# Cross attention over queries: operand stacks read during the projection, products four slots behind the scores

## The diff under test

A new projection stage replaces the old one for this attention. It stores the query parts in an order from which a stack is read, stores the keys already repeated to the 96 rows, and issues the reads of the keys and of the first eight query stacks between its own stores, on the same queue; the stacks are allocated outside both stages. The weights' columns are reordered on the host. In the attention the order of the work in a slot changes on TensorE, ScalarE and VectorE, the first group of rest scores moves behind the first scores, and the loads of later stacks also wait for the rest scores.

```diff
+        @block.sync                                   # stage_project_stacks
+        def _(sp):
+            for j, job in enumerate(jobs):             # jobs 0, 1: keys; 2 to 9: queries
+                sp.wait_ge(split, j + 1)
+                if j < 2:
+                    for row, copies, part in STACK_RUNS:
...
+                        sp.dma_start(dst, src.broadcast_to([P, copies, B * SK])).then_inc(stored[j], 16)
+                else:
+                    sp.dma_start(job.stores[0], parts[:, j % NB, :, :]).then_inc(stored[j % NB], 16)
+                if j == 2:
+                    for blk in range(2):
+                        sp.wait_ge(stored[blk], 16 * len(STACK_RUNS))
+                        for b in range(B):
+                            sp.dma_start(X.k[0:PROD, b * HEADS + blk * 8:b * HEADS + blk * 8 + 8, 0:SK],
+                                         G.ks_dram[blk, :, :, b * SK:(b + 1) * SK]).then_inc(keys_in, 16)
+                if j == 4:
+                    sp.wait_ge(stored[2], 16)
+                    sp.wait_ge(stored[3], 16)
+                if 4 <= j < 8:
+                    for n in range(X.ring // 4 * (j - 4), X.ring // 4 * (j - 3)):
+                        X.load(sp, Slot(0, n, X.ring), G.qs_dram)
+            sp.wait_ge(keys_in, 16 * 2 * B)
...
         @block.sync                                   # stage_attention_over_queries
             def slot(s):
                 sp.wait_ge(score_made, s.times(1, 1))
-                load(s + RING)
-            load_batch_keys(sp, 0, k_stack, G.kx_dram, batch_in[0])
-            for n in range(GS):
-                load(slot0(n))
-            load_batch_keys(sp, 1, k_stack, G.kx_dram, batch_in[1])
-            for n in range(GS, RING):
-                load(slot0(n))
+                sp.wait_ge(rest_made, s.turn(1, 1, GS))
+                X.load(sp, s + RING, G.qs_dram)
...
         @block.tensor
             def slot(s):
-                if rest_now(s):
-                    rest_ready(s + 2)
...
+                if has(s, 4):
+                    products(s + -4)
+                if has(s, 5):
+                    turn(s + -5)
                 scores(s)
-                if rest_now(s):
-                    rest_scores(s + 2)
-                if not s.known() or s.c >= 2:
-                    products(s + -2)
-                if not s.known() or s.c >= 3:
-                    turn(s + -3)
+                if group_at(s):
+                    rest_scores(group_at(s))
...
         @block.scalar
             def slot(s):
+                if has(s, 3):
+                    read_out(s + -3)
                 exponentials(s)
-                if not s.known() or s.c >= 2:
-                    read_out(s + -2)
-                if rest_now(s):
-                    rest_exponentials(s + 2)
-            rest_exponentials(slot0(0))
+                if group_at(s):
+                    rest_exponentials(group_at(s))
...
         @block.vector
             def slot(s):
                 maximum(s)
-                if not s.known() or s.c >= 1:
+                if has(s, 1):
                     invert(s + -1)
-                if rest_now(s):
-                    rest_maximum(s + 2)
-                if rest_now(s + -1):
+                if has(s, 5):
+                    normalise(s + -5)
+                if group_at(s):
+                    rest_maximum(group_at(s))
...
                     rest_invert(s + 1)
-                if not s.known() or s.c >= 3:
-                    normalise(s + -3)
-            rest_maximum(slot0(0))
-            rest_invert(slot0(0))
```

More of the change, by code:

```diff
@@ L162, in split_products, with split_read @@
         mm.then_inc(made, 1)
-def split_read(act, jobs, ps, full, parts, made, read, split, stored, first=0, last=None):
+def split_read(act, jobs, ps, full, parts, made, read, split, stored, first=0, last=None, at=(0, 1, 2)):
     for j, job in list(enumerate(jobs))[first:last]:
@@ L172, in split_read @@
         c = job.cols
-        for out in (full[:, j % NB, 0:c], parts[:, j % NB, 0, 0:c]):
+        for out in (full[:, j % NB, 0:c], parts[:, j % NB, at[0], 0:c]):
             act.activation(out, ps[:, j % NB, 0:c], ACT.Identity, bias=job.bias if job.bias is not None else 0.0,
@@ L177, in split_read, with split_rest @@
         act.sem_inc(read, 1)
-def split_rest(dve, jobs, full, parts, read, rest, split):
+def split_rest(dve, jobs, full, parts, read, rest, split, at=(0, 1, 2)):
     for j, job in enumerate(jobs):
         c = job.cols
-        f, p1, p2, p3 = full[:, j % NB, 0:c], *(parts[:, j % NB, n, 0:c] for n in range(3))
+        f, p1, p2, p3 = full[:, j % NB, 0:c], *(parts[:, j % NB, n, 0:c] for n in at)
         dve.wait_ge(read, 3 * j + 3)
@@ L383, in _, with __init__, load, loaded @@
             split_store(sp, jobs, parts, split, stored)
+HIGH_LAST = (2, 1, 0)
+STACK_RUNS = [(0, 3, 0), (3 * DH, 2, 1), (5 * DH, 1, 2)]
+class Stacks:
+    def __init__(self, nc, st, tag, ring):
+        sem, sb, psum = makers(nc, st, tag)
+        self.ring = ring
+        self.q = sb("q_stack", [P, ring, S], BF16)
+        self.k = sb("k_stack", [P, SLOTS, SKP], BF16)
+        self.ready = [sem(f"stack{r}") for r in range(ring)]
+    def load(self, sp, n, dram):
+        r = n.ring(self.ring)
+        for row, copies, part in STACK_RUNS:
+            rows = copies * DH
+            sp.dma_start(self.q[row:row + rows, r, :],
+                         dram[n.turn(1, 0, 8), 3 * DH - rows:3 * DH, n.c % 8, :]).then_inc(self.ready[r], 16)
+    def loaded(self, n):
+        return self.ready[n.ring(self.ring)], n.turn(16 * len(STACK_RUNS), 16 * len(STACK_RUNS), self.ring)
@@ new lines, in stage_project_stacks, with _ @@
+def stage_project_stacks(nc, G, tag, X, mq, mk, mv, scale, bq, bk, bv_row, spread=False):
+    with ExitStack() as st:
+        sem, sb, psum = makers(nc, st, tag)
+        full = sb("split_full", [P, NB, CH], F32)
+        parts = sb("split_parts", [P, NB, 3, CH], BF16)
+        qb = sb("q_bias", [P, 2], F32)
+        ps = psum("ps_split", [P, NB, CH], F32)
+        ps_v = psum("ps_v", [P, 2, CH], F32)
+        made, read, rest, split = sem("made"), sem("read"), sem("rest"), sem("split")
+        stored = [sem(f"stored{r}") for r in range(NB)]
+        v_made, v_read, qb_made, ones = sem("v_made"), sem("v_read"), sem("qb_made"), sem("ones")
+        keys_in = sem("keys_in")
+        jobs = []
+        for blk in range(2):
+            cols = slice(blk * P, (blk + 1) * P)
+            jobs.append(Job([(G.wmat[:, mk, k, cols], G.ctxT[:, k, 0:B * SK]) for k in range(2)], B * SK, 1.0,
+                            None if bk is None else G.fvec[:, bk, blk:blk + 1], STACK_RUNS))
+        for b, blk, half in ((b, blk, half) for b in range(B) for blk in range(2) for half in range(2)):
+            cols, c = slice(blk * P, (blk + 1) * P), 2 * b + half
+            dst = G.qs_dram[2 * b + blk, :, :, half * CH:(half + 1) * CH].rearrange("(t d) h c -> (d h) t c", d=DH)
+            jobs.append(Job([(G.wmat[:, mq, k, cols], G.xT[:, k, c * CH:(c + 1) * CH]) for k in range(2)], CH, scale,
+                            None if bq is None else qb[:, blk:blk + 1], [dst]))
+        block = st.enter_context(nc.Block())
+        vt = [(b, kt, a, n) for b in range(B) for kt, (a, n) in enumerate(((0, P), (P, SK - P)))]
+        @block.tensor
+        def _(pe):
+            split_products(pe, jobs, ps, made, read)
+            for j, (b, kt, a, n) in enumerate(vt):
+                if j >= 2:
+                    pe.wait_ge(v_read, j - 1)
+                outs = [(c * 32, 32) for c in range(4)] if spread and kt == 1 else [(0, n)]
+                for p, w in outs:
+                    for k in range(2):
+                        mm = pe.matmul(ps_v[p:p + w, j % 2, 0:D], G.ctxT[:, k, b * SK + a:b * SK + a + w],
+                                       G.wmat[:, mv, k, :], start=(k == 0), stop=(k == 1))
+                mm.then_inc(v_made, 1)
+        @block.vector
+        def _(dve):
+            if bq is not None:
+                dve.tensor_scalar(qb[:], G.fvec[:, bq, :], scale, None, ALU.mult).then_inc(qb_made, 1)
+            dve.memset(X.k[0:PROD, :, SK:SKP], 0.0).then_inc(ones, 1)
+            if spread:
+                dve.memset(G.Vx[:, :, :, DH:DH + 1], 1.0).then_inc(ones, 1)
+                dve.memset(G.Vx_rest[:, :, DH:DH + 1], 1.0).then_inc(ones, 1)
+            split_rest(dve, jobs, full, parts, read, rest, split, HIGH_LAST)
+            for j, (b, kt, a, n) in enumerate(vt):
+                dve.wait_ge(v_made, j + 1)
+                if spread and kt == 1:
+                    n, out = P, G.Vx_rest[:, b * HEADS:(b + 1) * HEADS, 0:DH]
+                else:
+                    out = G.Vx[0:n, b * HEADS:(b + 1) * HEADS, kt, 0:DH]
+                src = ps_v[0:n, j % 2, 0:D].rearrange("p (h d) -> p h d", d=DH)
+                if bv_row is None:
+                    dve.tensor_copy(out, src).then_inc(v_read, 1)
+                else:
```

(149 more changed lines are left out.)

## The computation

```python
qh = (q @ Wq.T).reshape(Bq, Nq, Hh, Dh).transpose(0, 2, 1, 3)
kh = (k @ Wk.T).reshape(Bq, Lk, Hh, Dh).transpose(0, 2, 1, 3)
vh = (v @ Wv.T).reshape(Bq, Lk, Hh, Dh).transpose(0, 2, 1, 3)
attn = jnp.einsum('bhnc,bhlc->bhnl', qh * scale, kh)
attn = jax.nn.softmax(attn, axis=2)                       # over the 1,024 queries
attn = attn / jnp.sum(attn, axis=-1, keepdims=True)       # over the 154 keys
out = jnp.einsum('bhnl,bhlc->bhnc', attn, vh)
```

## The kernel as it stood

| | us |
|---|---|
| median of 3 runs | 1586.39 (1585.32 to 1589.55) |
| the profiled execution's own time / its span | 1590.92 / 1589.2 |
| granted TensorE clock, mean of the span | 0.886 of full speed |
| projection stage, first matmul to last VectorE instruction | 513.3 to 538.0 |
| attention over queries, first matmul to last VectorE instruction | 557.4 to 655.2 |
| PE / DVE / ACT / POOL busy, whole span | 80% / 66% / 54% / 19% |

### Profiler output for the unedited kernel

How to read it: one execution, slowest core, us unless ns; L and a number is a source line. 1 busy time by engine, 2 the same in 40 slices (tenths; PEclk the granted TensorE clock), 3 DMA queues, 4 the chain that set the end, 5 groups by cost and what they waited for, 6 DMA issues and landing times. The chain is left out here.

```text
span 1589.2 us, 26086 instructions
## 1 busy us (share of the span) xinstructions
PE 1267.1 (80%) x8221; PEld 702.0 (44%) x8221; DVE 1051.9 (66%) x2077; ACT 862.4 (54%) x1499; POOL 300.8 (19%) x445
## 2 busy tenths in 40 slices
PE   5679999999977467779999999889145588874885
PEld 1222233333324223558878787744034233353663
DVE  4588888888825457665575757537986577644547
ACT  3347788888864256566666666437403245542232
POOL 0003333332010011020111102035550100022400
PEclk9579999999987879979999999989667779985987
DMA  8523333332200521124434343200000511104001
GB/s 292 151 72 102 115 103 117 99 106 72 72 1 1 134 73 68 40 79 136 144 137 142 137 140 137 76 0 0 0 1 8 128 62 52 37 27 143 1 1 66
DMA packets 88220, 130.05 MB, mean 82 GB/s; under 512 B 25161, under 2 KB 54218, under 8 KB 87634
## 3 DMA queue, kind: packets, MB, share of 16 engines
q1 hardware_dynamic: 87762, 128.12, 25.5%
q0 software_dynamic: 384, 1.05, 0.2%
HBM read 109.55 MB, written 19.30 MB: 81 GB/s over the span
## 5 line engine op out<-in xcount | busy, mean ns | idle before, releaser
L795 DVE TENSOR_REDUCE a_neg_max<-a_ps_max 128x1 f32<-128x1024 f32 x256 | 312.3, 1224 | 45.1 <-PE a_ps_max L660 29.9
L752 ACT ACTIVATE AT<-a_ps_ring 128x512 f32<-128x512 f32 x512 | 277.9, 595 | 82.2 <-PE a_ps_ring L668 81.2
L1685 PE MATMUL f_ps_h<-f_h_hi,f_w_hi 128*128 128x512 f32 x640 | 252.2, 394 | 8.0 <-DVE f_w_lo L1676 2.9
L1685 PE MATMUL f_ps_h<-f_h_lo,f_w_hi 128*128 128x512 f32 x640 | 250.4, 391 | 0.0
L660 PE MATMUL a_ps_max<-a_k_pairs,a_q_pairs 64*128 64x512 bf16 x512 | 192.6, 396 | 15.4 <-DMA a_k_pairs<-k_parts 8.8
L703 PE MATMUL a_ps_out<-AT,a_values 128*32 128x256 f32 x2048 | 164.7, 393 | 4.8 <-ACT a_out_raw L769 3.9
L664 PE MATMUL a_ps_ring<-a_q_pairs,a_k_pairs 64*128 64x512 bf16 x512 | 162.1, 385 | 1.4 <-DMA a_q_rest<-a_max_rows 1.1
L668 PE MATMUL a_ps_ring<-a_q_rest,a_k_rest 34*128 34x512 bf16 x512 | 159.7, 381 | 0.0
L1685 PEld LDWEIGHTS f_ps_h<-f_h_hi,f_w_hi 128*128 128x128 f32 x640 | 120.9, 189 | 38.6 <-POOL f_h_lo L1816 5.5
L1676 DVE TENSOR_TENSOR f_w_lo<-w_raw,f_w_hi 128x1024 fp32r<-128x1024 f32 (+1 forms) x96 | 112.6, 1175 | 31.3 <-ACT f_w_hi L1671 31.2
L1685 PEld LDWEIGHTS f_ps_h<-f_h_lo,f_w_hi 128*128 128x128 f32 x640 | 121.0, 189 | 24.7
(11 more groups left out here) (340 smaller groups left out, 2323.5 us busy)
## 6 DMA issues: line engine op xcount, KB each, us to landing
w_raw<-in_ffn_units SPq DMA_DIRECT2D x100, 512.0 KB, 3.5
a_q_pairs<-q_parts SPq DMA_DIRECT2D x128, 64.0 KB, 1.9
a_k_pairs<-k_parts SPq DMA_DIRECT2D x128, 64.0 KB, 1.9
qx_parts<-p_split_parts SPq DMA_DIRECT2D x32, 192.0 KB, 2.5
w_raw<-in_ffn_w SPq DMA_DIRECT2D x20, 256.0 KB, 2.5
k_parts<-ps_split_parts SPq DMA_DIRECT2D x32, 128.0 KB, 2.4
a_k_rest<-k_parts SPq DMA_DIRECT2D x64, 64.0 KB, 1.9
wmat<-in_wmat SPq DMA_DIRECT2D x1, 3584.0 KB, 14.9
```

Of the source, the lines that this page charges most:

```text
L752: act.activation(probs[:, t % EB, h * CH:(h + 1) * CH], ring[:, bank(f"S{t}{h}"), :], ACT.Exp).then_inc(exp_done, 1)
L795: dve.tensor_reduce(neg_max[:, n.ring(), m:m + 1], pm[:, m % 2, :], AX_X, ALU.max, negate=True).then_inc(max_done, 1)
L1685: mm = pe.matmul(out, w[:, slot, wcols], x, start=(first and n == 0), stop=(last and n == len(pairs) - 1))
```

## Forecast, written ahead of the run

The prediction took waiting for stacks, then the chain of a slot, as the bounds. From 1586.4 us it took 19 for waits, added 5 for the loop and 3 for the drain, and said 1575.5 us, 8 in 10 between 1568 and 1583.

## On the chip

The edit saved 0.72% of the run time.

The changed kernel takes 1576.95 us (median of 8 runs, 1571.93 to 1581.17) against 1587.5 us of the kernel before (8 runs on the same chips): ratio 0.9928, 95% interval 0.9908 to 0.9948, about 11.4 us faster. The profiled execution took 1574.55 us, span 1572.8 us, granted clock 0.893.

What follows compares the result with a forecast made beforehand.

Steps and rivals of the forecast that it cites:

- The early issue saves the waits at the start, 19 us.: Start of the attention: keys and eight stacks read during the projection remove TensorE's stack waits, about 10 and 9 us.
- The first scores come at about 548 us.: Start of the attention: 27 us of DMA work from 518 us, 30 with waits; first scores about 548, not after 557.41.
- DMA is far from busy, share 0.22.: Attention loop before the change: a slot takes 2.75 us, and DMA, at share 0.22, was taken as far from busy.
- The new order makes scores, maximum, filing and turn one serial cycle of 2.95 us.: Attention loop: maximum precedes filing, turn waits for filing, next scores stand behind turn; 2.95 us a slot against 2.75.
- That costs 5 us over 26 slots against 2.75 us before.: Attention loop: the serial cycle's 2.95 us a slot against 2.75 adds 5 us over 26 slots.
- The drain adds perhaps 3 us, and the first slots give about as much back.: Ends of the attention: draining four slots of products adds perhaps 3 us; first slots, without products, return about as much.
- The sum.: Whole kernel: 1586.4 - 19 + 5 + 3 makes 1575; with the fill's saving partly counted, 1575.5 us.

## Looking back

### Why the prediction held, and which of its steps did not

The forecast was 1575.5 us (1568 to 1583); measured were 1576.95 us. The main cause of the gain is another than the one it named. Each read of 48 or 32 rows of a query stack was described as three or two pieces of 16 rows before the change, and is described as one run of rows after it. With that layout, but the old order of work and the reads issued in the attention as before, the kernel took 1570.74 us, ratio 0.9880 [0.9863, 0.9896]. With the pieces put back into the old order with early reads it took 1587.39 us, ratio 0.9986, where it had been 0.9887.

- **The early issue saves the waits at the start, 19 us.** This step failed. The start gained 15.1 us (66.3 us to 51.2 up to the sixth maximum), and not by the early issue. With the reads of keys and stacks moved back into the attention, and nothing else, both stages took 135.5 us against 134.1; in the old order of work 126.2 against 125.9. What acts is the pieces: put back into the old order with early reads, they moved the sixth maximum from 54.1 to 66.0 us. Hiding a read under the projection pays little here, as it makes the projection longer: 32.4 us with all reads early, 31.6 with the keys alone early, 27.9 with none, 24.7 before the change. That stores and reads share DMA engines that the stores already keep busy (share 0.68 over 20 us before, 0.83 after) is a likely reason, not a tested one.
- **The first scores come at about 548 us.** They came at 547.58 us, but the projection began 3 us earlier in that profile. Counted from the projection's first matmul, the first matmul of the attention moved from 44.1 to 37.3 us, 6.9 us and not 9.4.
- **"DMA is far from busy, share 0.22."** This reading failed. A mean over 16 engines can't tell a few engines that never stop from many that pause: at the same bytes the traffic before runs without a pause at mostly 45 to 75 GB/s, and with undivided rows it comes in bursts up to 253 GB/s with pauses. In the eight slots around the middle of the loop the old order takes 2.69 us each with pieces and 2.48 without, and only with pieces do scores wait for a stack there, three times in the loop.
- A rule that bears on this stands in the Trainium skill, "DMA: Bandwidth & Descriptors", section "Why a DMA increments its semaphore by 16 and not by 1": a transfer uses the largest number of engines up to 16 that divides the slowest dimension on both sides, and one that SyncE issues takes the lowest-numbered ones. By that rule the 48-row read in pieces runs on 3 engines, the 32-row read on 2 and the 16-row read on 16, and undivided each runs on 16; an estimate by it gives the first engine 33 of the 96 rows of a slot. Two counts in the traces agree. The packets under 512 B are 7 a read with pieces and 16 a read without, which is what the rule gives if each engine that takes part adds one (7 is the mean of 3, 2 and 16); and two or three packets are under way for three quarters of the time with pieces. As to time, the packets of 2 KB took 84 ns in the median of their records and 96 ns by the mean share (kernel before, 590 to 620 us: 0.216 of 16 engines' 30 us over 1,079 packets), so 33 of them take an estimated 2.8 to 3.2 us, beside 2.7 us a slot measured. No row names the engines, so the rule agrees with the measurements and isn't proved by them.
- **The new order makes scores, maximum, filing and turn one serial cycle of 2.95 us.** The mechanism was right: the turn waits up to 1.01 us for the filing and the maximum 1.03 us for the scores, in nearly every slot, 2.86 us each. (The terms that were given add up to 2.98.) Swapping only maximum and filing on VectorE made a slot 2.04 us and the kernel 1558.07 us, ratio 0.9793.
- **That costs 5 us over 26 slots against 2.75 us before.** The loop lost 6.2 us: over its last 26 slots the kernel before took 2.62 us each, not 2.75. But that pace was itself slowed by the pieces. Against the old order with undivided reads, 2.47 us a slot, the new one loses 10.1 us in the loop and 1.0 in the drain; its shorter start (51.2 us against 54.1) gives 2.9 of that back. With the old order put back alone, both stages were 8.2 us shorter and the kernel took 1572.37 us, ratio 0.9887.
- **The drain adds perhaps 3 us, and the first slots give about as much back.** The drain added 1.0. The start gave 2.9 back, all of it before the first maximum (41.9 to 38.3 us), where the first rest scores moved behind the first scores and the projection was 1.0 us shorter; the five slots after it took 0.6 us more. The sum holds the drain but not this saving, though it speaks of counting a part of it: that would have made the number lower than 1575, not 1575.5.
- **The sum.** In the two stages the gain is 7.8 us (141.9 to 134.1), not 11: the start was given 3.9 us too much, the loop 1.2 too little and the drain 2.0 too much. The ratio of the totals stands for 11.4 us, so some 3.6 lie outside the stages that were changed. Every kernel of the experiments shows 2 to 4 us of this: with the pieces put back the stages took as long as before and the kernel still 2.2 us less (ratio 0.9986, interval up to 0.9996). What moves there was not found, and without it the forecast would have been some 5 us low. That it came within 1.5 us is in part luck.

### What to carry to other kernels

Before hiding a read behind other work, look at whether it is slow: try its rows on the DRAM side as one long dimension, not as a few pieces, and look at the DMA strip for pauses, not at its mean. When two engines hand work to each other twice in a slot, let each first do what the other waits for; here one swap of two operations on VectorE took 21.7 us off the two stages, more than the whole change had (7.8). And a test that undoes each part alone is due even where the total came out as forecast.

### What the runs showed of the hardware

- A read of a stack took 421 ns to issue (median) and 2.1 us to land as one run of rows, and 624 ns to issue in pieces of 16 rows, with the same bytes and row length.
- With the 24 stack reads behind all stores on the one queue the projection's computing took 31.6 us, with them in between 32.4 us; with the four reads of the keys behind the stores as well it took 27.9 us.
- In the old order with early reads, the stores of the queries took 7.4 us to land (median) when the reads came in pieces, against 3.0 us.
- At the same 73 to 74 GB/s and 2 KB a packet, reads in pieces of 16 rows kept two or three packets under way at once for 73 to 78% of the time and never fewer than two; as one run of rows they left 46% of the time with none.
